# A ninth embedding table is looked up by one-hot products instead of gathers

**Profiler page.** The page is one execution under the profiler, slowest core; times in us unless marked ns, Lnnn a source line. Parts: engine busy times, 40 slices in busy tenths (PEclk is TensorE's granted clock), DMA queues, the critical chain, the costliest instruction groups (busy, mean ns, idle before and its releaser), DMA issues.

```text
span 111.5 us, 3400 instructions
## 1 busy us (share of the span) xinstructions
PE 86.4 (77%) x1432; PEld 67.5 (61%) x1432; DVE 67.7 (61%) x146; ACT 60.5 (54%) x131; POOL 71.5 (64%) x79
## 2 busy tenths in 40 slices
PE   0009989898898989889759699889624997797992
PEld 0007846555564748468647598689514696487991
DVE  0089999999999999942557592223092184062321
ACT  5069898969779696341484376120680280166110
POOL 0767777777777777777777777777767776013000
PEclk9999999999999999999999999999995589999999
DMA  2889999997779996212122222222222212001000
GB/s 60 218 244 241 251 326 244 267 216 205 216 181 207 289 408 219 65 35 63 49 53 77 58 65 69 54 56 65 54 56 68 67 52 53 24 6 23 0 0 1
DMA packets 6740, 13.67 MB, mean 123 GB/s; under 512 B 2493, under 2 KB 2909, under 8 KB 6726
## 3 DMA queue, kind: packets, MB, share of 16 engines
q1 hardware_dynamic: 4326, 8.73, 28.3%
q0 software_dynamic: 2400, 4.74, 16.7%
HBM read 13.20 MB, written 0.00 MB: 118 GB/s over the span
## 4 chain that ended last, share of the span: by engine, by line
POOL 62%; issue 20%; PE 8%; DMA 4%; DVE 3%; ACT 1%
POOL rows L250 62%; DMA rows<-store,idx_sb 3%; PE ps_gram L461 2%; DMA idx_parts<-idx 2%; PE ps_mlp L484 2%; PE ps_turn L494 2%; DVE folded L284 1%; PE ps_gram L457 1%; PE ps_mlp L572 1%; PE ps_gram L451 1%; DVE stage L273 1%; ACT fields_t L290 1%; DVE y L415 0%; PE ps_turn L433 0%; DVE idx_sb L360 0%
## 5 line engine op out<-in xcount | busy, mean ns | idle before, releaser
L250 POOL DMA_INDIRECT rows<-store,idx_sb x72 | 69.7, 968 | 24.4 <-issue 21.6
L368 DVE TENSOR_SCALAR hot<-bid,row_sb 125x516 fp32r<-125x516 int32 x48 | 32.3, 750 | 3.1 <-DMA bid<-lookup_ids 3.1
L517 PE MATMUL ps_mlp<-hot,hi 125*128 125x512 f32 x64 | 21.2, 449 | 10.2 <-ACT hi L290 8.5
L517 PEld LDWEIGHTS ps_mlp<-hot,hi 125*128 125x128 f32 x64 | 12.3, 204 | 17.1 <-ACT hi L290 8.5
L451 PE MATMUL ps_gram<-fields_t 128*27 128x26 f32 x1024 | 14.6, 196 | 7.1 <-issue 3.2
L451 PEld LDWEIGHTS ps_gram<-fields_t 128*27 128x27 f32 x1024 | 12.1, 109 | 10.5 <-issue 7.7
L521 PE MATMUL ps_mlp<-hot,lo 125*128 125x512 f32 x64 | 16.9, 405 | 1.2 <-DVE lo L371 1.2
L521 PEld LDWEIGHTS ps_mlp<-hot,lo 125*128 125x128 f32 x64 | 11.5, 188 | 6.4 <-DVE lo L371 4.2
L273 DVE COPY stage<-ps_gram 27x224 f32<-27x224 f32 x16 | 6.1, 380 | 14.8 <-PE ps_gram L451 14.6
L290 ACT ACTIVATE fields_t<-ps_mlp 128x512 f32<-128x512 f32 x8 | 9.7, 1218 | 8.7 <-PE ps_mlp L521 8.7
L433 PE MATMUL ps_turn<-ident,rows 128*128 128x128 f32 x72 | 11.7, 288 | 2.9 <-DMA rows<-store,idx_sb 2.4
(11 more groups left out here) (33 smaller groups left out, 58.9 us busy)
## 6 DMA issues: line engine op xcount, KB each, us to landing
tab<-tbl SPq DMA_DIRECT2D x8, 448.0 KB
bid<-lookup_ids SPq DMA_DIRECT2D x8, 261.0 KB, 4.8
rows<-store,idx_sb POOLq DMA_INDIRECT x72, 4.8
w_folded_sb<-w_folded SPq DMA_DIRECT2D x1, 768.0 KB
w_sb<-w SPq DMA_DIRECT2D x1, 512.0 KB, 8.4
tab<-tbl SPq DMA_DIRECT2D x8, 52.0 KB
dense_sb<-dense_t SPq DMA_DIRECT2D x1, 256.0 KB
wd<-w_dense_a SPq DMA_DIRECT2D x1, 256.0 KB
```

The costliest lines, as they stand in the source:

```text
L250: pool.indirect_dma_start(out=rows[:, m, :], out_offset=None, in_=store[:, :], in_offset=bass.IndirectOffsetOnAxis(ap=idx_sb[:, m:m + 1], ...
L368: nc.vector.tensor_scalar(hot[:, k % 2, c, :], bid[0:VP, k % LOADS, :, 0:ID_RUN], row_sb[:, c:c + 1], None, ALU.is_equal).then_inc(hot_v, 1)
L517: nc.tensor.matmul(ps_mlp[:, k % 2, :], hi[:, k % 2, c, :], hot[:, k % 2, c, 0:BATCH], start=(c == 0), stop=False)
```

**Timings so far.**

- time, median of 3 runs (lowest to highest): 114.11 us (113.44 to 114.56)
- the profiled execution: its time, its span: 113.32 us, 111.5 us
- busy in the span: TensorE products, weight loads: 86.4 us, 67.5 us
- busy: VectorE, ScalarE, GpSimd: 67.7 us, 60.5 us, 71.5 us
- TensorE clock granted, mean: 0.969 of full speed
- chain that ended last, by engine: GpSimd 62%, issue 20%, TensorE 8%, DMA 4%, VectorE 3%, ScalarE 1%

**Task.**

```python
e = stack([tbl_f[ids[:, f]] for f in range(26)], axis=1)        # 512 x 26 x 128
combined = concatenate([dense[:, None, :], e], axis=1)          # 512 x 27 x 128
inter = einsum('bnd,bmd->bnm', combined, combined)[:, triu_i, triu_j]   # 351 pairs
h = concatenate([dense, inter, dense], axis=1)                  # 512 x 607
h = maximum(h @ W_top1 + b_top1, 0)                             # 607 -> 512
h = maximum(h @ W_top2 + b_top2, 0)                             # 512 -> 256
y = h @ W_top3                                                  # 256 -> 1
```

**Change tried.** A ninth table, of 1250 rows in ten chunks of 125, joins the lookups (k = 8). VectorE makes seven of its one-hot chunks and ScalarE three; TensorE has twenty products for it instead of sixteen. The gathers fall from 72 to 68 and the banks from 18 to 17. Row numbers are kept for both kinds of table, and the buffers that only odd tables use keep eight chunks. The turns that stand among the lookups come behind k = 6 and 7 instead of 5 and 6, and `ORDER` is another. At its end, a2/2 and a2/3 stand ahead of the last turn and c1 and b2 between the last turn and d3.

```diff
--- before.py
+++ after.py
@@ -36,16 +36,19 @@
 N_FIELDS = len(VOCAB)
 N = N_FIELDS + 1
 NJ = N - 1
-LOOKUP_ROWS = 1000
-LOOKED_UP = [f for f in range(N_FIELDS) if VOCAB[f] == LOOKUP_ROWS][:8]
+LOOKED_UP = [f for rows, n in ((1000, 8), (1250, 1)) for f in [f for f in range(N_FIELDS) if VOCAB[f] == rows][:n]]
 K = len(LOOKED_UP)
 GATHERED = [f for f in range(N_FIELDS) if f not in LOOKED_UP]
 G = len(GATHERED)
 SLOTS = [0] + [f + 1 for f in LOOKED_UP + GATHERED]
-VC = 8
-VP = LOOKUP_ROWS // VC
+VP = 125
+VCS = [VOCAB[f] // VP for f in LOOKED_UP]
+VC_ACT = [2 if vc == 8 else 3 for vc in VCS]
+VC_DVE = [vc - a for vc, a in zip(VCS, VC_ACT)]
+KINDS = sorted(set(VCS))
+ROW_AT = [sum(KINDS[:KINDS.index(vc)]) for vc in VCS]
+ROW_COLS = sum(KINDS)
 LOADS = 3
-VC_ACT = 2
 ID_ROWS, ID_RUN, ID_PITCH = 3, 172, 174
 IDS = ID_ROWS * ID_RUN
 
@@ -105,12 +108,12 @@
 
 
 ORDER = """
-t0 t1 t2 t3 t4 g0 g1 t5 t6 g2 t7 g3 g4 t8 g5 t9 g6 t10 g7 a0/0 a0/1 a0/2 a0/3 t11 b0 g8 a1/0 g9 t12 a1/1 a1/2 a1/3 t13 g10 g11 t14 g12 t15 c0 g13 b1 t16 a2/0 g14 a2/1 c1 t17 g15 a2/2 a2/3 d3 b2 a3/0 a3/1 a3/2 e3/0 a3/3 e3/1 e3/2 e3/3
+t0 t1 t2 t3 t4 g0 g1 t5 g2 t6 t7 g3 g4 g5 g6 t8 t9 g7 g8 t10 a0/0 a0/1 g9 t11 a0/2 a0/3 t12 g10 a1/0 g11 a1/1 a1/2 t13 b0 g12 a1/3 c0 t14 g13 b1 a2/0 t15 a2/1 g14 a2/2 a2/3 t16 c1 g15 b2 d3 a3/0 a3/1 a3/2 e3/0 a3/3 e3/1 e3/2 e3/3
 """
 STEPS = {"d": "dense", "t": "turn", "g": "gram", "a": "layer1", "b": "layer2", "c": "layer3", "e": "layer2_last"}
 
 SCHEDULE = [(STEPS[x[0]], *map(int, x[1:].split("/")), 0)[:3] for x in ORDER.split()]
-EARLY_TURNS = (5, 6)
+EARLY_TURNS = (6, 7)
 WD_AFTER = 9
 
 
@@ -141,17 +144,17 @@
         w3_sb = sb("w3_sb", [128, M2])
         b1_sb = sb("b1_sb", [128, M1])
         b2_sb = sb("b2_sb", [128, M2])
-        row_sb = sb("row_sb", [VP, 2 * VC])
+        row_sb = sb("row_sb", [VP, 2 * ROW_COLS])
         with ExitStack() as lookups:
             def early(name, shape, dt=F32):
                 return lookups.enter_context(nc.sbuf_tensor(name, shape, dt))
 
             bid = early("bid", [128, LOADS, ID_ROWS, ID_PITCH], I32)
-            tab = early("tab", [VP, LOADS, VC, D])
-            away = early("away", [VP, VC_ACT, IDS])
-            hi = early("hi", [VP, 2, VC, D], F32R)
-            lo = early("lo", [VP, 2, VC, D], F32R)
-            hot = early("hot", [VP, 2, VC, IDS], F32R)
+            tab = [early(f"tab{i}", [VP, max(VCS[i::LOADS]), D]) for i in range(LOADS)]
+            away = early("away", [VP, max(VC_ACT), IDS])
+            hi = [early(f"hi{i}", [VP, max(VCS[i::2]), D], F32R) for i in range(2)]
+            lo = [early(f"lo{i}", [VP, max(VCS[i::2]), D], F32R) for i in range(2)]
+            hot = [early(f"hot{i}", [VP, max(VCS[i::2]), IDS], F32R) for i in range(2)]
 
         stage = sb("stage", [N, 2, MOVED, TILE])
         h1 = sb("h1", [128, 2, M1, TILE])
@@ -215,14 +218,14 @@
             def lookup_loads(k):
                 b = k % LOADS
                 if k >= LOADS:
-                    sp.wait_ge(hot_v, (VC - VC_ACT) * (k - LOADS + 1))
-                    sp.wait_ge(away_ready, VC_ACT * (k - LOADS + 1))
+                    sp.wait_ge(hot_v, sum(VC_DVE[:k - LOADS + 1]))
+                    sp.wait_ge(away_ready, sum(VC_ACT[:k - LOADS + 1]))
                     sp.wait_ge(lo_ready, k - LOADS + 1)
                 sp.dma_start(bid[:, b].rearrange("p r i -> p (r i)"),
                              lookup_ids[k:k + 1, :].broadcast_to((128, ID_ROWS * ID_PITCH))).then_inc(s_bid[b], 16)
-                src = tables[k].rearrange("(p c) d -> p c d", c=VC)
+                src = tables[k].rearrange("(p c) d -> p c d", c=VCS[k])
                 for p0, p1 in ((0, VP // 16 * 16), (VP // 16 * 16, VP)):
-                    sp.dma_start(tab[p0:p1, b], src[p0:p1]).then_inc(s_tab[b], 16)
+                    sp.dma_start(tab[b][p0:p1, 0:VCS[k]], src[p0:p1]).then_inc(s_tab[b], 16)
 
             sp.dma_start(idx_parts[:], idx).then_inc(s_idx, 16)
             for k in range(K):
@@ -292,7 +295,7 @@
 
             act.wait_ge(s_idx, 16)
             for i, sign in enumerate((1.0, -1.0)):
-                nc.scalar.activation(row_sb[:, i * VC:(i + 1) * VC], idx_parts[0:VP, 2 * GATHERS:], ACT.Copy,
+                nc.scalar.activation(row_sb[:, i * ROW_COLS:(i + 1) * ROW_COLS], idx_parts[0:VP, 2 * GATHERS:], ACT.Copy,
                                      scale=sign).then_inc(row_ready, 1)
 
             def split(k):
@@ -300,9 +303,9 @@
                 act.wait_ge(s_tab[k % LOADS], 32 * (k // LOADS + 1))
                 if k >= 2:
                     act.wait_ge(looked_up, k - 1)
-                halves = 2 if k == 0 else 1
-                for c in range(0, VC, VC // halves):
-                    copy(hi[:, k % 2, c:c + VC // halves], tab[:, k % LOADS, c:c + VC // halves])\
+                part = VCS[k] // 2 if k == 0 else VCS[k]
+                for c in range(0, VCS[k], part):
+                    copy(hi[k % 2][:, c:c + part], tab[k % LOADS][:, c:c + part])\
                         .then_inc(hi_ready, 1)
 
             act.wait_ge(row_ready, 2)
@@ -312,13 +315,14 @@
                     act.wait_ge(s_bid[k % LOADS], 16 * (k // LOADS + 1))
                     if k >= 1:
                         act.wait_ge(hot_a, k)
-                    c0 = VC - VC_ACT
-                    for c in range(c0, VC):
+                    c0 = VC_DVE[k]
+                    for c in range(c0, VCS[k]):
+                        at = ROW_COLS + ROW_AT[k] + c
                         nc.scalar.activation(away[:, c - c0, :], bid[0:VP, k % LOADS, :, 0:ID_RUN], ACT.Abs,
-                                             bias=row_sb[:, VC + c:VC + c + 1]).then_inc(away_ready, 1)
+                                             bias=row_sb[:, at:at + 1]).then_inc(away_ready, 1)
                     split(k)
-                    act.wait_ge(away_ready, VC_ACT * (k + 1))
-                    nc.scalar.activation(hot[:, k % 2, c0:VC, :], away[:, 0:VC - c0, :], ACT.Relu,
+                    act.wait_ge(away_ready, sum(VC_ACT[:k + 1]))
+                    nc.scalar.activation(hot[k % 2][:, c0:VCS[k], :], away[:, 0:VC_ACT[k], :], ACT.Relu,
                                          bias=1.0, scale=-1.0).then_inc(hot_a, 1)
                 if k == K:
                     copy_turned(act, copy, 1)
@@ -364,11 +368,13 @@
                 dve.wait_ge(s_bid[k % LOADS], 16 * (k // LOADS + 1))
                 if k >= 2:
                     dve.wait_ge(looked_up, k - 1)
-                for c in range(VC - VC_ACT):
-                    nc.vector.tensor_scalar(hot[:, k % 2, c, :], bid[0:VP, k % LOADS, :, 0:ID_RUN], row_sb[:, c:c + 1], None,
+                for c in range(VC_DVE[k]):
+                    at = ROW_AT[k] + c
+                    nc.vector.tensor_scalar(hot[k % 2][:, c, :], bid[0:VP, k % LOADS, :, 0:ID_RUN], row_sb[:, at:at + 1], None,
                                             ALU.is_equal).then_inc(hot_v, 1)
                 dve.wait_ge(hi_ready, k + 2)
-                nc.vector.tensor_tensor(lo[:, k % 2], tab[:, k % LOADS], hi[:, k % 2].bitcast(F32), ALU.subtract)\
+                nc.vector.tensor_tensor(lo[k % 2][:, 0:VCS[k]], tab[k % LOADS][:, 0:VCS[k]],
+                                        hi[k % 2][:, 0:VCS[k]].bitcast(F32), ALU.subtract)\
                     .then_inc(lo_ready, 1)
 
             def relu2(t):
@@ -507,19 +513,19 @@
                 if k >= 2:
                     pe.wait_ge(lookup_copied, k - 1)
                 pe.wait_ge(hi_ready, k + 2 if k else 1)
-                for c in range(VC):
-                    if k == 0 and c == VC // 2:
+                for c in range(VCS[k]):
+                    if k == 0 and c == VCS[0] // 2:
                         pe.wait_ge(hi_ready, 2)
-                    if c < VC - VC_ACT:
-                        pe.wait_ge(hot_v, (VC - VC_ACT) * k + c + 1)
-                    elif c == VC - VC_ACT:
+                    if c < VC_DVE[k]:
+                        pe.wait_ge(hot_v, sum(VC_DVE[:k]) + c + 1)
+                    elif c == VC_DVE[k]:
                         pe.wait_ge(hot_a, k + 1)
-                    nc.tensor.matmul(ps_mlp[:, k % 2, :], hi[:, k % 2, c, :], hot[:, k % 2, c, 0:BATCH],
+                    nc.tensor.matmul(ps_mlp[:, k % 2, :], hi[k % 2][:, c, :], hot[k % 2][:, c, 0:BATCH],
                                      start=(c == 0), stop=False)
                 pe.wait_ge(lo_ready, k + 1)
-                for c in range(VC):
-                    last = nc.tensor.matmul(ps_mlp[:, k % 2, :], lo[:, k % 2, c, :], hot[:, k % 2, c, 0:BATCH],
-                                            start=False, stop=(c == VC - 1))
+                for c in range(VCS[k]):
+                    last = nc.tensor.matmul(ps_mlp[:, k % 2, :], lo[k % 2][:, c, :], hot[k % 2][:, c, 0:BATCH],
+                                            start=False, stop=(c == VCS[k] - 1))
                 last.then_inc(looked_up, 1)
 
             for k in range(K):
```

(4 more changed lines are left out.)

**Forecast.** GpSimd's gathers set the end before; with the change TensorE would be behind them. Its last turn's waits end at 95.7 us, plus 13.0 behind: span 108.7 against 111.5, 2.8 less; forecast 111.3 us, range 109.4 to 113.6.

**Outcome.** The edit cost 2.6% of the run time.

| | before | changed |
|---|---|---|
| time, median (lowest to highest) | 113.85 us (113.44 to 114.56) | 117.08 us (116.44 to 118.54) |
| profiled execution: time, span | 113.32, 111.5 us | 116.44, 114.6 us |

The ratio is 1.0258, with a 95% interval of 1.0156 to 1.036: the changed kernel is slower by some 3 us. In the table each median is of four runs. Medians are over all runs of a kernel and ratios over its fast runs alone, so the two can differ, by up to a microsecond.

A forecast was written before the change was run, and what follows sets the result against it.

The forecast's parts named there:

- two blocks of layer one (1.9 us): Gram stage: two layer-one blocks now come ahead of the last turn and add 1.9 us to TensorE's work there.
- The ninth lookup costs 6.2 us: One-hot stage: seven more VectorE compares and a subtraction start TensorE's gram stage at about 55.2 instead of 49.0 us.
- Four gathers less end them 5.0 us earlier: GpSimd's gathers: the last is issued at 88.6 instead of 93.6 us and has landed at 91.7 us.
- From there TensorE needs 40.5 us to the last turn's fourth transpose: Gram stage, from about 55.2 us: 39.5 us of TensorE work and issue idle, a microsecond of copy waits, ending at 95.7.
- the stretch at half clock: Gram stage: 2.4 us of TensorE's busy time, from a clock granted at 0.51, should vanish without long waits.
- 3.2 us of issue idle: Gram stage: TensorE's idle issue time before grams, 3.2 us, stays as it was.
- The end shrinks from 14.8 to 13.0 us: Behind the last turn: b2, 1.8 us, moves into TensorE's wait for the grams' copies, leaving 13.0 of 14.8 us.
- The way to slower: waits for copies recur, 117 us: Gram stage: the other 7.1 us of idle recur as grams follow their turns' copies; about 117 us; slower given 0.09.

The follow-up runs named there:

- the old head alone put back: Changed kernel with the order of before from t0 to b1 and early turns behind k = 5 and 6, its new end kept: 116.18 us, ratio 1.0134.

**Why the prediction was wrong.**

The forecast was 111.3 us, faster; measured were 117.08 us against 113.85, slower by 2.6%. The main cause of the loss is TensorE's new order. With the order of before put back, and all else of the change kept, the kernel took 114.11 us, ratio 1.000 (0.994 to 1.006). Under it lies that the ninth table turned a kernel that waited for gathers into one that TensorE bounds, which starts its gram stage (the products of every sample) 6.3 us later and makes up too little of it. That is the likely reason why there was no gain with the old order either. The forecast had counted two blocks of layer one (1.9 us) ahead of the last turn and no other cost of the order.

- *The ninth lookup costs 6.2 us.* Right: the lookups ended at 55.24 instead of 48.94 us, 6.3 later. With that lookup left out the kernel took 110.92 us, 6.2 less.
- *Four gathers less end them 5.0 us earlier.* They ended 2.8 us earlier (the last was issued at 90.75 instead of 93.56 us), since two gathers were long: 2.50 us at 51.5 us, where the longest of before took 1.56, and 2.02 us at 9.8 us. It didn't matter, as the last turn (the transposes of the last four gathers) came at 100.0 us. That TensorE would be behind the gathers was right.
- *From there TensorE needs 40.5 us to the last turn's fourth transpose.* This step failed: it took 45.1 us. The forecast let the stretch at half clock vanish (2.4 us) and kept 3.2 us of issue idle and one of waits. Measured, TensorE was busy 38.0 instead of 36.3 us and idle 7.1 instead of 4.2. The stops inside grams, with every operand there, grew to 5.0 us, and the clock was granted at 0.50 for 6.8 us in all, each time behind or within such a stop. I had taken the half clock for a sign of a TensorE that waits for others, and the stops for a fixed sum; but the clock falls in a TensorE that is late as well, where sixteen transposes took 1.70 + 1.97 us instead of about 2.1, and the stops grow. The first four of seven ended some 250 instructions apart, 2 to 3 us behind packets of the instruction queue; that reading instructions is their cause is likely and not isolated.
- *The end shrinks from 14.8 to 13.0 us.* This failed too: it was 14.3. The 1.8 us of the third tile's layer two (b2), moved ahead of the last tile's dense part (d3), were to be won, but the transfer of the last tile's products now ended 1.1 us after TensorE was ready for them, and only 0.5 us was won. Two blocks of layer one, a2/2 and a2/3, 1.9 us, which had filled the wait for the copies, were now ahead of the last turn and on the path. With the old place of these blocks and of b2 alone put back the kernel took 115.08 us.
- *The way to slower: waits for copies recur, 117 us.* That rival's time came out by luck, as its mechanism didn't: grams waited for the engines' copies for 1.4 us, less than the 3.8 of before (VectorE 2.5, ScalarE 1.3); stops, half clock and the order took the time.

Together the two failed steps miss 4.6 + 1.3 = 5.9 us, and the spans are 114.6 measured and 108.7 forecast.

The idea behind the change was not wrong in kind. With half as many gram instructions in both kernels, the changed one took 109.58 and the other 112.57 us: 3.0 us faster, as TensorE had room. (Both then compute every second sample's gram with its neighbour's weights, so this is a test and no kernel to use.) In the same pair the kernel before gained 1.5 us only, since its turns waited 9.0 us for gathers.

What stays open: where the part of the 3 us lies that the order's tail does not cost. The profile gives the tail 1.4 us; with the old head alone put back the kernel took 116.18 us, and its 95% interval (ratio 1.005 to 1.022) overlaps that of the changed kernel (1.016 to 1.036). Nor is it known whether the order would cost as much in a kernel whose TensorE is early, and what share of TensorE's gram time is the supply of instructions rather than the products.

**What to carry to other kernels.**

Before moving work from an engine that sets the end to one that comes second, ask for the idle time of the second in that stage by its kind: here only waits for the first engine were won back, while stops inside runs of small instructions and the clock that fell behind them stayed or grew. When the bound moves, look at the order again: blocks put ahead of the last gather's turn can be free only while that gather is late; here it was not, and they cost 1.4 of their 1.9 us, as the wait behind the last gram had lost its filling. Two changes in one (a table moved, an order made for it) should be timed apart: here one was neutral and the other cost 3 us. And where two executions of one order differ by a microsecond before the orders part, read an order's cost from the stretch that it changes.

**What the runs showed of the hardware.**

- TensorE stopped inside gram runs with all operands there, up to 2.25 us at a time and 5.0 us in all. The first four of the seven stops stood some 250 instructions apart (125 to 127 products with their weight loads) and next to 16 KB packets of the instruction queue. With half the gram instructions (1024 fewer) the queue had 7 packets instead of 11 and TensorE stopped once, for 2.4 us.
- A gram's time followed its instructions more than its columns: 64 products of 26 columns took 0.9 us in a row of grams (1.81 for two) and down to 0.73 alone, 32 of 52 columns 0.5 in a row (0.94 for two) and 0.57 alone. All grams together were busy 14.4 us with 1024 products and 9.1 with 512.
- What half clock did to the grams differs. In the changed kernel the 96 products at 63.16 us, at 0.50, took 1.34 us, 14 ns each as the 128 at 57.11 us at full clock. In the kernel before, the gram at 84.64 us, at low clock (0.51 from 83 to 90 us), took 1.12 us, against 0.74 at full clock at 97.73 us; but single grams at full clock took 0.73 to 1.28 us in the two kernels. The transposes went from 1.04 to 1.70 and 1.97 us for eight. The Trainium skill, "TensorE: Matmul & The Clock Gate", section "What's actually happening", has a gate that follows how busy the array has been; the rows agree, as both falls stand behind or within a stop.
- One gather took 2.50 us instead of 0.95, at 51.5 us, just behind the last large loads (329 GB/s from 45 to 50 us, 39 GB/s from 50 to 55). It is no chance event: in every profile with nine lookups a gather of 2.49 to 2.51 us stands at 51.4 to 51.8 us, and in the three with eight lookups one of 1.56 or 1.57 us at 46.2 to 46.9 us. Its cause was not isolated. Changed kernel, then before; start, us:

```profile
51.46 2.50 POOL L253 DMA_INDIRECT rows<-store,idx_sb  x1 [0.30 <-issue]
...
46.55 1.56 POOL L250 DMA_INDIRECT rows<-store,idx_sb  x1 [0.30 <-issue]
```
